# Attention probabilities of ten graphs transposed by VectorE and a DRAM round trip instead of TensorE, with a new instruction order

### What does this kernel compute?

```python
# block 0, for x [64, 128, 384], adj [64, 128, 128]
q, k, v = split_heads(x @ Wq + bq), split_heads(x @ Wk + bk), split_heads(x @ Wv + bv)
scores = einsum('bhqd,bhkd->bhqk', q, k) / sqrt(32) + beta * adj       # beta is one number
scores = where(adj > 0, scores, -9e15)
probs = softmax(scores, axis=-1)
out = einsum('bhqk,bhkd->bhqd', probs, v)                # the product needs probs with keys on the partitions
x = layernorm(x + out)
# block 1: two graph layers: softmax(h h^T) * adj, three linear maps, context, layer norm, relu
# block 2: attention again (bias adj + adj, rows that are all zero give 0), then @ Wo.T + bo
# block 3: two graph layers: h (h W_left)^T and h (h W_right)^T, exp, * adj, context, layer norm, relu
```

### Which lines change?

For ten of the sixteen attentions (pairs 1, 2, 3, 5 and 6, both graphs) the 12 transposes on TensorE and the 3 copies on ScalarE are gone. The scores of such a graph are written as four blocks of 12 x 32 key columns, so that one block row is contiguous. VectorE transposes the whole 128 x 1536 tile in 32 x 32 blocks into the scores tile, one DMA writes it to an internal DRAM tensor (0.79 MB), and four DMAs read it back, each to 32 partitions, in runs of 384 numbers (1536 bytes). The product with the values reads the result in runs of 32 columns. The next pair's scores of the same `g` wait until the write to DRAM is over. For the same pairs the keys are evicted by ScalarE in place of VectorE. Beta is loaded as one number and spread by one more tiny transpose. The loads of `x` are in more pieces and in another order, the warm-up matmuls are 24 in place of 17, and the instructions of all engines and of the DMA queue stand in a new order.

```diff
         self.k_bias = sb("k_bias", [P, CH])
         self.v_bias = sb("v_bias", [P, 2, D])
         self.o_bias = sb("o_bias", [P, D])
-        self.beta = sb("beta", [P, 1])
+        self.beta = sb("beta", [1, 1])
         self.minus_beta = sb("minus_beta", [P, 1])
 
...
-        self.x_loaded = [sem("x_loaded_0"), sem("x_loaded_1"), sem("x_loaded_rest")]
+        self.x_loaded = [sem(f"x_loaded_{n}") for n in ("0", "1", "pair_1", "rest")]
...
+        self.probs_turned = both("probs_turned")
+        self.probs_parted = both("probs_parted")
+        self.probs_joined = both("probs_joined")
...
+EXCHANGED = [(1, 0), (1, 1), (2, 0), (2, 1), (3, 0), (3, 1), (5, 0), (5, 1), (6, 0), (6, 1)]
+KEYS_ON_SCALAR = [1, 2, 3, 5, 6]
+
+
+def exchanges(k, g):
+
+    return sum(1 for n in EXCHANGED if n[1] == g and n[0] <= k)
+
+
+def turns(k, g, b):
+
+    return sum(3 for n in range(2 * k + g) if (n // 2, n % 2) not in EXCHANGED) + b + 1
+
+
+def blocks(tile, g):
+
+    return tile[:, g, :, :].rearrange("p h t -> p (h t)").rearrange("p (b h r) -> p b h r", b=HC, h=H)
+
+
+def head_of(tile, k, g, pos):
+
+    return blocks(tile, g)[:, :, pos, :] if (k, g) in EXCHANGED else tile[:, g, pos, :]
+
+
+def like_head(ap, k, g):
+
+    return ap.rearrange("p (b r) -> p b r", b=HC) if (k, g) in EXCHANGED else ap
+
+
...
+    def part_probs(k, g):
+
+        sp.wait_ge(core.probs_turned[g], exchanges(k, g))
+        sp.dma_start(spare[g, :, :], core.scores[:, g, :, :].rearrange("p h t -> p (h t)")).then_inc(
+            core.probs_parted[g], 16)
+
+    def join_probs(k, g):
+
+        sp.wait_ge(core.probs_parted[g], 16 * exchanges(k, g))
+        parts = spare[g, :, :].rearrange("(a i) (b n) -> b i a n", a=HC, b=HC)
+        for b in range(HC):
+            sp.dma_start(blocks(core.probs, g)[b * HD:(b + 1) * HD, :, :, :].rearrange("p a h r -> p a (h r)"),
+                         parts[b, :, :, :]).then_inc(core.probs_joined[g], 16)
+
...
+    load_x(1, 1, 2)
     load_x(0, 0, 1)
+    load_first(2)
     load_first(0)
-    load_x(1, 1, 2)
     load_first(1)
-    load_first(2)
     load_matrix(1)
+    load_matrix(2)
     load_adj(0, 0, 2)
-    load_matrix(2)
     load_v_bias(0)
-    load_x(2, 2, 8)
+    load_x(2, 2, 4)
+    load_rows1(0)
     load_adj(1, 2, 8)
-    load_rows1(0)
+    load_x(3, 4, 8)
     load_rows1(1)
+    load_matrix(4)
     load_matrix(3)
-    load_matrix(4)
     load_matrix(5)
+    load_adjT(0)
+    part_probs(1, 0)
+    join_probs(1, 0)
+    load_matrix(7)
+    part_probs(1, 1)
+    join_probs(1, 1)
+    part_probs(2, 0)
+    load_matrix(6)
+    join_probs(2, 0)
+    part_probs(2, 1)
+    join_probs(2, 1)
+    load_matrix(8)
+    part_probs(3, 0)
     load_v_bias(1)
     load_o_bias()
-    load_adjT(0)
-    load_adjT(1)
-    load_matrix(6)
-    load_matrix(7)
-    load_matrix(8)
+    join_probs(3, 0)
+    part_probs(3, 1)
+    join_probs(3, 1)
     load_matrix(9)
     load_matrix(10)
     load_matrix(11)
+    load_matrix(13)
     load_matrix(12)
-    load_matrix(13)
+    load_adjT(1)
     load_matrix(14)
+    load_matrix(15)
     load_rows3(0)
     load_rows3(1)
-    load_matrix(15)
+    part_probs(5, 0)
+    join_probs(5, 0)
+    part_probs(5, 1)
+    join_probs(5, 1)
+    part_probs(6, 0)
     load_matrix(16)
+    join_probs(6, 0)
     load_matrix(17)
+    part_probs(6, 1)
+    join_probs(6, 1)
     load_matrix(18)
     load_adjT(2)
     load_adjT(3)
...
-WARM_UPS = 6, 3, 8
+WARM_UPS = 12, 2, 10
 IDENTITY_READY, CONSTS = 3, 8
 
 
@@ -534,7 +602,7 @@
 
     def transpose_x(k, g):
         if k < PAIRS:
-            pe.wait_ge(core.x_loaded[g if k == 0 else 2], 16)
+            pe.wait_ge(core.x_loaded[g if k == 0 else min(k + 1, 3)], 16)
...
-        banks.claim(b, core.pT_ready, 6 * k + 3 * g + b + 1)
+        banks.claim(b, core.pT_ready, turns(k, g, b))
         for i in range(4):
             mm = pe.transpose(ps[:, b, i * P:(i + 1) * P], core.probs[:, g, 4 * b + i, :], ident[:, :])
         bank = bank_pv(k, g)
-        pe.wait_ge(core.pT_ready, 6 * k + 3 * g + 3)
+        if (k, g) in EXCHANGED:
+            pe.wait_ge(core.probs_joined[g], 16 * HC * exchanges(k, g))
+        else:
+            pe.wait_ge(core.pT_ready, turns(k, g, 2))
         if k < PAIRS:
             banks.claim(bank, core.heads_ready, 2 * k + g + 1)
         else:
             banks.claim(bank, core.oT_low_ready, 2 * (k - PAIRS) + g + 1)
         for c in range(CH):
             for i in range(HC):
-                mm = pe.matmul(ps[i * HD:(i + 1) * HD, bank, c * P:(c + 1) * P], core.v[:, g, HC * c + i, :],
-                               core.probs[:, g, CH * i + c, :], start=True, stop=True)
+                mm = pe.matmul(like_head(ps[i * HD:(i + 1) * HD, bank, c * P:(c + 1) * P], k, g),
+                               core.v[:, g, HC * c + i, :], head_of(core.probs, k, g, CH * i + c), start=True,
+                               stop=True)
         mm.then_inc(core.pv_done, 1)
...
-                mm = pe.transpose(ps[:, SMALL_BANK, CH * n + c:CH * n + c + 1], column, ident[0:1, 0:1])
+                pe.transpose(ps[:, SMALL_BANK, CH * n + c:CH * n + c + 1], column, ident[0:1, 0:1])
+        mm = pe.transpose(ps[:, SMALL_BANK, 2 * CH:2 * CH + 1], core.beta[:, :].broadcast_to([1, P]), ident[0:1, 0:1])
         mm.then_inc(core.small_rows_turned, 1)
 
     def warm_up(part):
...
     pe.wait_ge(core.consts, IDENTITY_READY)
-
-
     transpose_x(0, 0)
     warm_up(1)
     transpose_x(0, 1)
-    turn_small_rows()
     warm_up(2)
     project_q(0, 0)
     project_q(0, 1)
+    turn_small_rows()
     project_q(0, 2)
     project_k(0, 0)
     project_k(0, 1)
@@ -789,20 +860,20 @@
     transpose_x(1, 0)
     transpose_x(1, 1)
     head_scores(0, 1)
-    project_k(1, 0)
-    transpose_probs(0, 0, 0)
-    transpose_probs(0, 0, 1)
     project_q(1, 0)
     project_q(1, 1)
+    transpose_probs(0, 0, 0)
+    project_q(1, 2)
+    transpose_probs(0, 0, 1)
+    project_k(1, 0)
+    project_k(1, 1)
     transpose_probs(0, 0, 2)
-    project_k(1, 1)
     transpose_probs(0, 1, 0)
+    project_v(1, 0)
     heads_product(0, 0)
-    project_q(1, 2)
     transpose_probs(0, 1, 1)
+    transpose_probs(0, 1, 2)
     turn_heads(0, 0)
-    project_v(1, 0)
-    transpose_probs(0, 1, 2)
     project_k(1, 2)
     heads_product(0, 1)
     project_v(1, 1)
...
     project_q(2, 0)
     head_scores(1, 1)
+    project_q(2, 1)
     project_k(2, 2)
-    project_q(2, 1)
-    transpose_probs(1, 0, 0)
-    transpose_probs(1, 0, 1)
-    transpose_probs(1, 0, 2)
     project_q(2, 2)
+    transpose_x(3, 0)
+    linear(0, 0, 0, 0)
+    transpose_h(0, 0, 1)
     project_v(2, 0)
-    transpose_probs(1, 1, 0)
-    heads_product(1, 0)
-    transpose_probs(1, 1, 1)
-    transpose_h(0, 0, 1)
-    linear(0, 0, 0, 0)
-    turn_heads(1, 0)
     project_v(2, 1)
-    transpose_x(3, 0)
     transpose_x(3, 1)
     head_scores(2, 0)
+    project_k(3, 0)
+    heads_product(1, 0)
+    project_k(3, 1)
     linear(0, 0, 0, 1)
-    project_k(3, 0)
-    project_k(3, 1)
+    turn_heads(1, 0)
+    project_k(3, 2)
     head_scores(2, 1)
-    project_k(3, 2)
     project_q(3, 0)
     project_q(3, 1)
-    transpose_probs(1, 1, 2)
-    transpose_probs(2, 0, 0)
-    transpose_probs(2, 0, 1)
+    similarity(0, 0, 1)
+    linear(0, 0, 0, 2)
     heads_product(1, 1)
-    similarity(0, 0, 1)
+    linear(0, 0, 1, 0)
+    transpose_delta(0, 0, 0)
     turn_heads(1, 1)
     project_v(3, 0)
-    transpose_delta(0, 0, 0)
-    linear(0, 0, 0, 2)
-    linear(0, 0, 1, 0)
     transpose_h(1, 0, 0)
     context(0, 0, 0)
-    transpose_probs(2, 0, 2)
     linear(0, 0, 1, 1)
     transpose_delta(0, 0, 1)
-    heads_product(2, 0)
     transpose_h(1, 0, 1)
     linear(0, 0, 1, 2)
-    transpose_probs(2, 1, 0)
+    heads_product(2, 0)
     similarity(1, 0, 0)
-    transpose_probs(2, 1, 1)
+    turn_heads(2, 0)
     project_q(3, 2)
     context(0, 0, 1)
-    turn_heads(2, 0)
     linear(1, 0, 0, 0)
     linear(1, 0, 0, 1)
     linear(1, 0, 0, 2)
@@ -873,113 +933,106 @@
...
     project_out(4, 0)
     heads_product(4, 1)
-    project_k(6, 0)
-    project_k(6, 1)
     head_scores(5, 1)
     project_out(4, 1)
+    project_k(6, 0)
     project_q(6, 0)
+    project_k(6, 1)
+    project_k(6, 2)
     project_q(6, 1)
-    project_v(6, 0)
-    transpose_probs(5, 0, 0)
-    transpose_probs(5, 0, 1)
-    transpose_probs(5, 0, 2)
-    project_k(6, 2)
-    heads_product(5, 0)
     project_q(6, 2)
     transpose_h(4, 0, 0)
     transpose_h(4, 0, 1)
     head_scores(6, 0)
-    project_v(6, 1)
-    transpose_probs(5, 1, 0)
-    transpose_probs(5, 1, 1)
     transpose_x(7, 0)
     transpose_x(7, 1)
-    transpose_probs(5, 1, 2)
+    project_v(6, 0)
+    project_v(6, 1)
+    heads_product(5, 0)
+    project_k(7, 0)
...
-        act.dma_start(core.beta[:, :], row(a["L0_gnn_beta"], 1)).then_inc(core.small_rows_loaded, 16)
+        act.dma_start(core.beta[:, :], a["L0_gnn_beta"].rearrange("(o n) -> o n", o=1)).then_inc(core.small_rows_loaded, 16)
...
```

(283 more changed lines are left out.)

1062 lines of the change are left out of this document (460 added, 602 removed).

### What does the profiler show before the change?

One profiled execution on the slowest core, in us unless ns is written; L12 is line 12 of the kernel. 1 busy time (PEld: TensorE's weight loads), 2 busy tenths in 40 slices (PEclk: granted clock), 3 DMA queues, 4 the chain that ended last, 5 costly groups with the idle time before them and its releaser, 6 DMA issues. The chain is left out here.

```text
span 405.7 us, 9390 instructions; the slowest of 8 cores (402.5 to 405.7 us)
## 1 busy us (share of the span) xinstructions
PE 387.7 (96%) x3192; PEld 358.9 (88%) x3192; DVE 291.0 (72%) x1070; ACT 232.5 (57%) x721; POOL 199.8 (49%) x303
## 2 busy tenths in 40 slices
PE   6999999999999999999999999999999999999980
PEld 6989999889998899999988899998999999999860
DVE  1464769559678778887898979868665646467786
ACT  3368995785723734241738888758774363453452
POOL 2200250731355744755476672361863453475786
PEclk9799999999999999999999999999999999999996
DMA  5896044002300000301006303011000000000012
GB/s 180 236 141 160 2 100 143 2 1 61 101 17 3 2 0 2 116 2 58 2 3 116 34 29 101 19 59 60 2 2 2 10 3 2 15 2 20 2 55 82
DMA packets 14931, 19.74 MB, mean 49 GB/s; under 512 B 1058, under 2 KB 14884, under 8 KB 14884
## 3 DMA queue, kind: packets, MB, share of 16 engines
q1 hardware_dynamic: 14736, 19.14, 18.6%
q10 hardware_dynamic: 148, 0.00, 0.0%
HBM read 17.57 MB, written 1.57 MB: 47 GB/s over the span
## 5 line engine op out<-in xcount | busy, mean ns | idle before, releaser
L1229 ACT ACTIVATE probs<-scores,neg_max 128x128 f32<-128x128 f32 x192 | 74.4, 393 | 13.2 <-DVE neg_max L1768 12.8
L103 PE MATMUL psum<-high,hT_low 128*128 128x384 f32 x192 | 69.7, 363 | 0.0
L104 PE MATMUL psum<-low,hT_high 128*128 128x384 f32 x192 | 64.7, 337 | 0.0
L105 PE MATMUL psum<-high,hT_high 128*128 128x384 f32 x192 | 64.6, 337 | 0.0
L1768 DVE CUSTOM_DVE_ANT_0 scores<-psum,edge_bias 128x128 f32<-128x128 f32 x192 | 43.0, 285 | 7.4 <-issue 4.3
L103 PE MATMUL psum<-xT_high,low 128*128 128x256 f32 x144 | 42.7, 296 | 0.4 <-DVE xT_low L1732 0.4
L103 PE MATMUL psum<-hT_high,low 128*128 128x256 f32 x144 | 41.9, 291 | 0.6 <-DVE hT_low L1942 0.6
L2743 POOL TENSOR_TENSOR y_vareps<-y_meanvar,ln_eps 128x1 f32<-128x1 f32 x32 | 10.7, 334 | 63.6 <-DVE y_meanvar L1846 63.5
L2777 POOL TENSOR_TENSOR z<-z,gain 128x384 f32<-128x384 f32 x28 | 28.5, 1022 | 26.5 <-DVE z L1936 17.0
L1260 ACT ACTIVATE x<-y,y_shift,y_rstd 128x384 f32<-128x384 f32 x30 | 21.0, 704 | 34.6 <-POOL y_shift L2750 34.4
L104 PE MATMUL psum<-xT_low,high 128*128 128x256 f32 x144 | 40.7, 283 | 0.0
(11 more groups left out here) (154 smaller groups left out, 1117.7 us busy)
## 6 DMA issues: line engine op xcount, KB each, us to landing
out_dram<-x SPq DMA_DIRECT2D x8, 192.0 KB, 1.9
x<-in_x_dram SPq DMA_DIRECT2D x1, 1152.0 KB, 13.8
raw<-in_L_gnn_WlT_dram SPq DMA_DIRECT2D x2, 576.0 KB, 9.2
raw<-in_L_gnn_WsT_dram SPq DMA_DIRECT2D x2, 576.0 KB, 7.1
raw<-in_L_gnn_WrT_dram SPq DMA_DIRECT2D x2, 576.0 KB, 4.6
raw<-in_L_gnn_W_leftT_dram SPq DMA_DIRECT2D x2, 576.0 KB, 4.7
raw<-in_L_gnn_W_rightT_dram SPq DMA_DIRECT2D x2, 576.0 KB, 4.9
raw<-in_L_gnn_W_linT_dram SPq DMA_DIRECT2D x2, 576.0 KB, 4.5
```

Source lines behind the costliest of these rows:

```text
L103: pe.matmul(out, sl, mh, start=(i == 0), stop=False)
L104: pe.matmul(out, sh, ml, start=False, stop=False)
L105: last = pe.matmul(out, sh, mh, start=False, stop=(i == n - 1))
L1229: ins = act.activation(core.probs[:, g, pos, :], core.scores[:, g, pos, :], ACT.Exp, scale=-1.0, bias=core.neg_max[:, g, pos:pos + 1], acc ...
```

### How long did it take before?

| | before |
|---|---|
| median of 3 runs | 407.62 us (407.39 to 408.37) |
| span of the profiled execution, slowest core | 405.7 us (cores 402.5 to 405.7) |
| TensorE matmul (PE) busy | 387.7 us, 96% |
| TensorE weight load (PEld) busy | 358.9 us, 88% |
| VectorE (DVE) busy | 291.0 us, 72% |
| ScalarE (ACT) busy | 232.5 us, 57% |
| GpSimd (POOL) busy | 199.8 us, 49% |
| DMA | 19.74 MB, mean 49 GB/s |

### Did it help?

Slower: a run takes 3.0% more time than it did.

The changed kernel takes 419.92 us, against 407.5 us for the kernel before: 1.0299 times as long (95% interval 1.0263 to 1.0335), so 3% slower. The 419.92 us is the median of four runs, of which one was slow (431.56 us, with two cores at a clock of 0.914); the ratio compares the fast runs alone, and their median is 419.21 us. The profiled execution has a span of 418.9 us on its slowest core (412.4 to 418.9 over the eight).

The account below looks back on a forecast made before the run. The prediction took TensorE to bound the kernel where the change acts. It counted 9 us in the first half and 3.3 us in block 2, 12.3 us, from 407.6 to 395.3, rounded to 395.5 us, range 390 to 402.

Parts of the forecast that it names:

- TensorE bounds the kernel there: In 60:100 and 210:290, where the change acts, TensorE is busy 40.00, 39.7 and 39.3 of 40 us, so removing its work shortens the kernel.
- The 120 transposes are worth 16.4 us: Removing 120 transposes at 0.137 us each takes 16.4 us off TensorE: 9.9 in blocks 0 and 1, 6.6 in block 2.
- The copies leave ScalarE 17 us lighter: The 30 copies removed with the transposes, 0.59 us each, leave ScalarE 17 us lighter, which was not the bound.
- VectorE fills up in block 2, which halves 6.6 us: In 210:290 VectorE has 72.9 us of work in a stretch cut to 73.4, so only 3.3 of 6.6 us count.
- The exchange arrives late: Rival: the exchange lands late, 2 us of waiting for each of ten graphs costs 20 us, giving 411 us; slower had 0.06.

### Why was the prediction wrong?

**What happened.** The prediction forecast 395.5 us, 12 us faster; the kernel took 419.9 us, 12.4 us slower. The step that failed is the one that was left out of the sum: the new order of the instructions and loads, together with the keys' move to ScalarE, had no price at all. It is the main cause of the loss. With the 120 transposes of ten graphs left out and nothing in their place, the old order took 401.7 us and the new one 417.5 us: 15.8 us. Taking the transposes off gave 6.0 us (407.7 to 401.7 us), and the ten transposes on VectorE (the turns) and the exchange through DRAM together cost 2.4 us more (417.5 to 419.9 us). These three terms are differences of the runs in a row, so that they add up to the measured time is no test of them.

**"TensorE bounds the kernel there": right,** and it stayed so. But an engine that is busy for 40.00 of 40 us is that busy only in an order that covers each wait with other work. Before, the score product of one graph stood behind two projections that covered an eviction by VectorE; in the new order it stands directly behind the product that is evicted, and TensorE waits 1.29 us. On one core TensorE was idle for 4.3 us of 280 (100:380) in the old order, and for 10.6 us in the new one, with the transposes gone in both. A pause also adds to the busy time, because matmuls overlap in a row (a transpose lasts 0.27 us and adds 0.10 us there) and the last one ahead of a pause is overlapped by none. The busy time of TensorE on that core was 374.9 us in the old order and 381.4 us in the new one; 2.0 us of the difference are added warm-up matmuls; the other matmuls are the same but for one tiny transpose.

**"The 120 transposes are worth 16.4 us": too much, they were worth 6.0 us.** The step took the group's busy time over its count, 0.137 us, as what one transpose adds. On the timeline before, twelve of them lie in a row:

```profile
51.21 1.47 PE L603 MATMUL psum<-ident,probs 128*128 128x128 f32 x12
52.44 0.37 PE L103 MATMUL psum<-xT_high,low 128*128 128x256 f32 x1
```

The group's busy time counts 1.47 us here, but from the start of the first to the start of the next matmul are only 1.23 us, 0.103 us for each, or 12.3 us for 120. TensorE's busy time fell by about as much in the old order (from 386.7 to 374.9 us on one core). Some 4.6 us of it came back as new idle time on that core (404.3 less 386.7 is 17.6 us, 397.1 less 374.9 is 22.2 us), at waits for the other engines. So the removal alone, without any cost, would have given half of the forecast.

**"The copies leave ScalarE 17 us lighter": it became 10.6 us lighter** (232.5 to 221.9 us busy). The sum took the fifteen key evictions off VectorE and did not put them on ScalarE. With the transposes left out in the old order, moving only these evictions to ScalarE brought the kernel from 401.7 to 406.6 us.

**"VectorE fills up in block 2, which halves 6.6 us": the work was right, its price was not.** The turns measured 1.77 us each, 17.7 us in all, against an estimate of 17, and VectorE was busy for 72.8 us of 80 in 210:290, against 72.9 forecast. Their price depends on the order. With the turns put into the old order the kernel took 417.4 us, 15.7 us more than without them. In the new order they cost about 2 us (419.3 us with them, 417.5 us without, and the intervals of the two overlap). The Trainium skill, "VectorE: DVE Perf Modes", section "The three transpose paths", says that VectorE transposes 32 x 32 blocks only, which is why the turn has to be completed by an exchange; here one such instruction over 128 x 1536 numbers took 1.77 us.

**"The exchange arrives late" was the strongest rival, and most of the slower result was not its doing.** Taking out the write and the reads left 419.3 us, and keeping them but not waiting for them gave 417.7 us. The rival counted 2 us of waiting for each of ten graphs; in the profiled execution TensorE waited at one or two of the ten, for 0.9 to 7.4 us in all, depending on the core. That does show in the spans: the cores that waited 7.4 and 5.7 us took 418.9 and 418.1 us, and a third one took 418.0 us with a wait of 4.6 us that a late weight load caused. The two cores with the least of such waits took 413.0 and 412.4 us, which is still more than any core of the kernel before (402.5 to 405.7 us). The rival's mechanism is real where there is no distance. In the old order the turns and the exchange together took the kernel from 401.7 to 484.8 us, 67 us of it behind the turns, with one wait of 18.6 us. So at the old places this exchange loses far more than it saves, and the new order that this change makes for it costs more than the transposes gave.

**What is not settled.** How the 15.8 us divide. The keys' move cost 4.8 us in the old order; the keys were not put back in the new one, where TensorE's waits for their eviction are 0.2 us at most, so this share may be another there. One matrix of weights was loaded later than before; it landed so late that on six of eight cores of the changed kernel ScalarE held up TensorE behind it, for 0.3 to 4.6 us, which no core of the kernel before shows. I estimate it at some 2 us of the 15.8 us, since the slowest core of the run without turns and exchange had such a wait of 3.4 us, and the quickest cores of the two runs still differ by 13.7 us (395.3 and 409.0 us). The old order of the loads was not tried in the changed kernel. The blocked layout and the start were not run apart either. The rows speak against them: an exponential took 394 ns against 393, a score reduction 284 against 285 ns, a scaling 1056 against 1041 ns; and on one core the first score product started at 19.0 us in the run of the old order and in that of the new. Which of the many moves of instructions costs most is open.

### What carries over to other kernels?

When a kernel's bottleneck engine is busy for 96% of the span, its order of instructions can be worth more than the work that is taken out (15.8 against 6.0 us here). A diff that rewrites the order has to be given a term and a range of its own, and one run with the work left out in the old and in the new order prices it (401.7 and 417.5 us). What an instruction costs in a pipelined engine is read from starts in a row, not from the group's busy time, and what its removal gives can be less again, since the engine then waits for the others. An instruction that moves to another engine has to be added there as well. In no run here did the exchange through DRAM pay: it was cheap only in an order made for it, and that order cost more than it saved.

### What did the runs show of the hardware?

One exchange, with loads between its write and its four reads in the queue, took longer than most. The DMA issues of the changed kernel on core 4:

```profile
105.13 0.34 SPq L505 DMA_DIRECT2D exchanged_probs<-scores  x1
105.52 0.43 SPq L465 DMA_DIRECT2D v_bias<-in_L_gnn_bv_dram  x1
105.99 0.92 SPq L465 DMA_DIRECT2D o_bias<-in_L_gnn_bo_dram  x1
110.32 3.07 SPq L513 DMA_DIRECT2D probs<-exchanged_probs  x4
```

The reads were issued 5.2 us behind the write, where the seven exchanges of this core without a load between had 3.3 to 4.3 us. The product that waited for these reads started at 120.80 us, 15.7 us behind the issue of the write. Over the ten exchanges of this core the median from issue to landing is 3.5 us for a write and 4.1 us for a read, and 9.1 us the longest. That the loads are the cause was not tested. The Trainium skill, "DMA: Bandwidth & Descriptors", section "Anatomy of one DMA", gives a DMA a fixed part of about 2.0 us (measured there on GpSimd's DMAs), most of it the wait for the receipt of the last byte. Here no write or read of the exchange landed in less than 2.7 us.

The wait of 5.09 us ahead of that product also cost clock. Core 4, stretches around it:

```profile
105.00:115.00 10.00, 10.00 (x63) 9.22 (x62) 7.09 (x20) 2.80 (x7) 2.66 (x4) 1.00 0.69 128
115.00:120.80 5.80, 0.70 (x6) 0.41 (x5) 1.17 (x4) 0.46 (x2) 0.00 (x0) 0.94 0.60 118
120.80:125.00 4.20, 4.20 (x36) 3.82 (x37) 0.28 (x1) 0.49 (x1) 0.00 (x0) 0.50 0.01 4
125.00:130.00 5.00, 5.00 (x21) 4.45 (x21) 5.00 (x18) 0.00 (x0) 1.26 (x1) 0.81 0.00 0
```

The columns are the span of the stretch, the busy time of TensorE, its weight loads, VectorE, ScalarE and GpSimd, then the granted clock, the DMA share and GB/s. TensorE was busy for all of 105:115 at full clock (2.4 GHz) and then for 0.70 of 5.80 us. It ran for all of 120.80:125.00 at 0.50 of the full clock (1.2 GHz), and in 125:130 at 0.81 on the mean. The product took 1.51 us, where at full clock it takes 0.86 us.
